# Batched 512x512 products on eight cores: the gathered matrices staged by output tiles instead of contraction chunks

## The chip, the cores and the metric

One Trainium2 chip, 8 cores. Each core runs the same program on 4 of the 32 batch elements. The metric is the device time of the slowest core in microseconds, for one launch.

## The reference

Inputs: `x` (32, 512, 512) float32, `itok_B_1_98` (32 integers from 1 to 98) and the table `L0_cond_T` (100, 512, 512) float32. What is computed:

```python
Tb = T[fwd_steps - 1]
x = x + jnp.einsum('bij,bjk->bik', Tb, x)
```

So y[b] = x[b] + T[tok[b] - 1] @ x[b], in float32. The kernel adds 1 to the diagonal of T where it wants the added x for free, since (T + I) x = x + T x.

## The kernel before

**Tiles.** Each matrix lies in SBUF as 128 partitions by 4 chunks by 512. Batch elements 0 to 2 are done plainly, the fourth (LAST) by Strassen's seven block products. Each float32 value is split in two float32r parts: `high` is a cast (ScalarE), `low` is the value minus high (VectorE). A product is three matmuls: T high by x high, T low by x high, T high by x low. A matmul streams 128x512 of x against a 128x128 weight of T and adds to one PSUM bank; `y_sum0` and `y_sum1` hold 4 banks each, and the batch elements take turns.

**T.** GpSimd gathers T[b] from the table in DRAM with indirect transfers, in pieces whose chunks `PIECES` (L45) lists: 1, 1, 2 for b = 0; 2, 2 for b = 1; 4 for b = 2 and 3. Before the change, chunk c of T is contraction chunk c: 128 values of j on the partitions, all 512 output rows i in the free dimension. Each gather, when issued, adds one to `gather_begun`.

**x.** SP issues the loads of x (L160 to L166). The first pair of x[0]'s chunks goes at once; the others wait for `gather_begun` at 2, 3, 4, 6 and 7, so that they come after certain gathers. Stores of finished elements follow on the same queue (L169).

**TensorE (L205 to L246).** 18 matmuls on zeros warm it up. Then for each element the loop runs over contraction chunks c outside and output tiles m inside, so that a chunk of T and a chunk of x give 12 matmuls: 4 of both high parts (L221 or L238), 4 of T's low part (L225 or L242), 4 of x's low part (L222 or L246). It waits for `x_high_ready`, `t_high_ready`, `t_low_ready` and `x_low_ready` by counts, each just ahead of the four matmuls that need it. For chunk 0 of element 0 the order is pairs of L221 and L222, one pair for each tile, then the four of L225. All four tiles of an element end with its last chunk. The seven block products follow (L268 to L272).

**ScalarE and VectorE** work through lists written out by hand. ScalarE: `cast_x` (L283), `cast_t` (L289, L306), `copy_y` of elements 1 and 2 (L310), block operands (L314, L317). The first piece of T[0] is cast in two parts, 128 and 384 columns (L296, L298). VectorE: `cut_x` (L363), `cut_t` (L369), `add_one` on T's diagonal (L375), `add_x` of element 0 (L381), sums and cuts for Strassen (L385 to L395), results (L453 to L466).

The loops that set TensorE's order:

```python
for c in range(TILES):
...
    for m in range(TILES):
        nc.tensor.matmul(tile(b, m), t_high[s][:, c, columns(m)], x_high[s][:, c],
                         start=(c == 0), stop=False)
```

## Time and profile before

| | |
|---|---|
| median of 2 runs | 61.51 us |
| the two runs | 60.83 and 62.2 us |
| profiled run | 60.83 us |
| span of its slowest core (core 3) | 59.3 us |
| spans of the 8 cores | 58.0 to 59.3 us |
| DMA | 12.64 MB, mean 213 GB/s |

The span runs from the first to the last instruction of a core; the run's own time is longer by what lies around it. PE is TensorE (PEld its weight loads), DVE VectorE, ACT ScalarE, POOL GpSimd, SP the queue that issues x. PEclk is the granted TensorE clock as a share of 2.4 GHz. A name such as `y_sum` stands for all its buffers. "<-" behind a row names what ended the idle time before it. Lines with an L are those of the kernel before.

### The profile page before, as it was taken

Reading aid. Unit: us, or ns where it says so; the run is one execution under the profiler, and the core shown is the slowest. Engines: PE = TensorE matmul, PEld = TensorE weight load, DVE = VectorE, ACT = ScalarE, POOL = GpSimd, SP = SyncE. Lnnn points to the kernel's source line nnn. Section 1 sums busy time; section 2 is a strip of 40 time slices with the busy share of each in tenths; the row PEclk is TensorE's granted clock in tenths of the full one; section 3 lists DMA queues with packets and bytes.
Section 4 is the critical chain, followed back from the end, with each engine's and each line's share of the span. In section 5 each row is a group of like instructions: output and inputs, shape, how many; then the busy total and the mean of one; then the engine's idle time right before and its main releaser. Section 6 shows DMA issues by size and latency. Waiting matters only on the chain.

```text
span 59.3 us, 771 instructions; the slowest of 8 cores (58.0 to 59.3 us)
## 1 busy us (share of the span) xinstructions
PE 53.7 (91%) x246; PEld 42.4 (72%) x246; DVE 37.8 (64%) x73; ACT 27.8 (47%) x51; POOL 8.0 (13%) x14
## 2 busy tenths in 40 slices
PE   0999959849999999999999999999999999999920
PEld 0333327538888888888888888888888999999810
DVE  1030084044483995299999999999996006999730
ACT  2700470083433913730299996699980069003000
POOL 2028888781000000000000000000000000000000
PEclk9999999999998888888888888888889999999999
DMA  0566679999999998999999956920000000492882
GB/s 0 24 75 232 183 129 221 236 278 324 308 301 318 346 348 279 382 365 315 326 326 415 415 227 254 387 83 0 0 0 0 0 11 0 177 431 100 308 307 98
DMA packets 3188, 12.64 MB, mean 213 GB/s; under 512 B 496, under 2 KB 752, under 8 KB 2288
## 3 DMA queue, kind: packets, MB, share of 16 engines
q1 hardware_dynamic: 2160, 8.26, 40.0%
q0 software_dynamic: 880, 4.19, 24.0%
q10 hardware_dynamic: 144, 0.13, 0.6%
q8 instruction: 2, 0.03, 0.2%
q14 instruction: 2, 0.02, 0.1%
HBM read 8.39 MB, written 4.19 MB: 212 GB/s over the span
## 4 chain that ended last, share of the span: by engine, by line
PE 74%; DMA 15%; POOL 2%; DVE 2%; issue 1%; ACT 1%
PE y_sum L238 19%; PE y_sum L246 19%; PE y_sum L242 19%; DMA t_in<-table,index 11%; PE y_sum L268 6%; PE y_sum L272 6%; PE y_sum L270 6%; DMA token<-tokens 4%; POOL t_in L188 2%; ACT t_high L289 1%; DVE t_in L466 1%; DVE index L405 0%; DVE bounded L402 0%; DVE wrap L404 0%
## 5 line engine op out<-in xcount | busy, mean ns | idle before, releaser
L238 PE MATMUL y_sum<-x_high,t_high 128*128 128x512 f32 x44 | 13.1, 425 | 1.0 <-ACT t_high L289 1.0
L242 PE MATMUL y_sum<-x_high,t_low 128*128 128x512 f32 x44 | 13.0, 422 | 0.0
L246 PE MATMUL y_sum<-x_low,t_high 128*128 128x512 f32 x44 | 13.0, 422 | 0.0
L363 DVE TENSOR_TENSOR x_low<-x_in,x_high 128x512 fp32r<-128x512 f32 x12 | 8.2, 692 | 5.6 <-ACT x_high L283 5.5
L369 DVE TENSOR_TENSOR t_low<-t_in,t_high 128x512 fp32r<-128x512 f32 x12 | 8.3, 688 | 5.1 <-ACT t_high L289 3.8
L238 PEld LDWEIGHTS y_sum<-x_high,t_high 128*128 128x128 f32 x44 | 9.2, 211 | 3.2 <-issue 1.4
L242 PEld LDWEIGHTS y_sum<-x_high,t_low 128*128 128x128 f32 x44 | 9.2, 210 | 1.9
L246 PEld LDWEIGHTS y_sum<-x_low,t_high 128*128 128x128 f32 x44 | 9.3, 210 | 1.9
L283 ACT CAST x_high<-x_in 128x512 fp32r<-128x512 f32 x12 | 7.3, 617 | 6.5 <-DMA x_in<-x 6.5
L306 ACT CAST t_high<-t_in 128x512 fp32r<-128x512 f32 x8 | 4.9, 617 | 6.6 <-DVE t_in L375 6.6
L268 PE MATMUL y_sum<-x_high,t_low 128*128 128x256 f32 x28 | 8.0, 285 | 0.0
L205 PE MATMUL y_sum<-zeros 128*128 128x512 bf16 x18 | 6.7, 553 | 1.4 <-DVE zeros L398 1.4
L270 PE MATMUL y_sum<-x_low,t_high 128*128 128x256 f32 x28 | 7.9, 283 | 0.0
L272 PE MATMUL y_sum<-x_high,t_high 128*128 128x256 f32 x28 | 7.9, 283 | 0.0
L188 POOL DMA_INDIRECT t_in<-table,index x7 | 7.1, 1020 | 4.5 <-DVE index L405 2.9
L205 PEld LDWEIGHTS y_sum<-zeros 128*128 128x128 bf16 x18 | 2.3, 132 | 5.3 <-issue 3.5
L268 PEld LDWEIGHTS y_sum<-x_high,t_low 128*128 128x128 f32 x28 | 5.4, 191 | 0.2 <-issue 0.2
L270 PEld LDWEIGHTS y_sum<-x_low,t_high 128*128 128x128 f32 x28 | 5.4, 192 | 0.0
L272 PEld LDWEIGHTS y_sum<-x_high,t_high 128*128 128x128 f32 x28 | 5.4, 192 | 0.0
L310 ACT COPY x_in<-y_sum 128x512 f32<-128x512 f32 x8 | 4.1, 596 | 0.0
L289 ACT CAST t_high<-t_in 128x512 fp32r<-128x512 f32 x3 | 1.9, 619 | 4.0 <-DMA t_in<-table,index 4.0
L375 DVE TENSOR_TENSOR t_in<-t_in,eye 128x128 f32<-128x128 f32 x12 | 2.8, 289 | 0.7 <-DMA t_in<-table,index 0.7
(43 smaller groups left out, 41.9 us busy)
## 6 DMA issues: line engine op xcount, KB each, us to landing
out<-x_in SPq DMA_DIRECT2D x3, 1024.0 KB, 4.0
x_in<-x SPq DMA_DIRECT2D x2, 1024.0 KB, 19.5
x_in<-x SPq DMA_DIRECT2D x3, 512.0 KB, 9.8
out<-t_in SPq DMA_DIRECT2D x3, 256.0 KB, 2.1
x_in<-x SPq DMA_DIRECT2D x2, 256.0 KB, 7.1
out<-t_in SPq DMA_DIRECT2D x1, 128.0 KB, 1.8
out<-t_in ACTq DMA_DIRECT2D x1, 128.0 KB, 1.8
t_in<-table,index POOLq DMA_INDIRECT x7, 10.4
```

The source lines that it names most:

```text
L188: gather = pool.indirect_dma_start(t_in[b][:, c:c + chunks].rearrange("p c n -> p (c n)"), None, table, bass.IndirectOffsetOnAxis(ap=index ...
L205: warm = nc.tensor.matmul(y_sum[1][:, 0].rearrange("p (r n) -> p r n", r=N // P), zeros[:], zeros[:].unsqueeze(1).broadcast_to([P, N // P, ...
L238: nc.tensor.matmul(tile(b, m), t_high[s][:, c, columns(m)], x_high[s][:, c], start=(c == 0), stop=False)
L242: nc.tensor.matmul(tile(b, m), t_low[s][:, c, columns(m)], x_high[s][:, c], start=False, stop=False)
L246: last = nc.tensor.matmul(tile(b, m), t_high[s][:, c, columns(m)], x_low[s][:, c], start=False, stop=(c == TILES - 1))
L268: nc.tensor.matmul(bank(i)[:, m], low, right_high[k][:, c], start=(first and c == 0 and (m == 0 or i == 2)), stop=False, skip_group_check= ...
L270: nc.tensor.matmul(bank(i)[:, m], high, right_low[k][:, c], start=False, stop=False, skip_group_check=True)
L272: last = nc.tensor.matmul(bank(i)[:, m], high, right_high[k][:, c], start=False, stop=True, skip_group_check=True)
L283: cast = nc.scalar.copy(x_high[b % SLOTS][:, c], x_in[b][:, c])
L306: nc.scalar.copy(t_high[b % SLOTS][:, c], t_in[b][:, c])._wait_ge(one_added, ones_before(b) + c + 1).then_inc(t_high_ready, 1)
L363: nc.vector.tensor_tensor(x_low[s][:, c], x_in[b][:, c], x_high[s][:, c].bitcast(F32), ALU.subtract)._wait_ge(x_high_ready, b * TILES + c ...
L369: nc.vector.tensor_tensor(t_low[s][:, c], t_in[b][:, c], t_high[s][:, c].bitcast(F32), ALU.subtract)._wait_ge(t_high_ready, b * TILES + c ...
```

## The change

T's table is laid out on the host so that chunk m of T[b] is output tile m: 128 output rows i, all 512 values of j as four blocks of 128. The weights of tile m and contraction chunk c are `t_high[:, m, columns(c)]`; the diagonal block of `add_one` has the same place as before, and the block products of the last element take their left operand with the two indices swapped.

TensorE's loops are turned around: for each tile m and then for each chunk c, both high parts, then x's low part, then T's low part. Tiles 0 and 1 of element 0 are done over chunks 0 and 1 of x[0] first (6 matmuls each) and over chunks 2 and 3 after that. `product_ready` rises tile by tile. A tile waits for t_high and t_low before its first matmul (only tile 0 of element 0 has the low part's wait between).

x[0]'s chunks 2 and 3 are one transfer, issued when the first gather has been issued; x[1]'s first pair waits for the third gather instead of the fourth. T[2] comes in two gathers of two tiles. The lists of ScalarE and VectorE follow the new order.

The diff, cut to its core:

```diff
-PIECES = {0: (1, 1, 2), 1: (2, 2), 2: (4,), 3: (4,)}
+PIECES = {0: (1, 1, 2), 1: (2, 2), 2: (2, 2), 3: (4,)}
...
-        value = {f"A{i + 1}{j + 1}": t_in[LAST][:, corner[j], half[i]] for i in range(2) for j in range(2)}
+        value = {f"A{i + 1}{j + 1}": t_in[LAST][:, corner[i], half[j]] for i in range(2) for j in range(2)}
...
-            sp.dma_start(x_in[0][:, 2], x[0, :, 2])._wait_ge(gather_begun, 2).then_inc(x_loaded[0, 2], 16)
-            sp.dma_start(x_in[0][:, 3], x[0, :, 3])._wait_ge(gather_begun, 3).then_inc(x_loaded[0, 3], 16)
-            sp.dma_start(x_in[1][:, 0:2], x[1, :, 0:2])._wait_ge(gather_begun, 4).then_inc(x_loaded[1, 0], 16)
+            sp.dma_start(x_in[0][:, 2:4], x[0, :, 2:4])._wait_ge(gather_begun, 1).then_inc(x_loaded[0, 2], 16)
+            sp.dma_start(x_in[1][:, 0:2], x[1, :, 0:2])._wait_ge(gather_begun, 3).then_inc(x_loaded[1, 0], 16)
...
                 return slice(m * P, (m + 1) * P)
-            pe.wait_ge(x_low_ready, 1)
-            for tiles in (range(1), range(1, TILES)):
-                pe.wait_ge(t_high_ready, 1 + (tiles[0] > 0))
-                for m in tiles:
-                    nc.tensor.matmul(tile(0, m), t_high[0][:, 0, columns(m)], x_high[0][:, 0], start=True, stop=False)
-                    nc.tensor.matmul(tile(0, m), t_high[0][:, 0, columns(m)], x_low[0][:, 0], start=False, stop=False)
+            def high_high(b, m, c):
+                s = b % SLOTS
+                nc.tensor.matmul(tile(b, m), t_high[s][:, m, columns(c)], x_high[s][:, c], start=(c == 0), stop=False)
+            def high_low(b, m, c):
+                s = b % SLOTS
+                nc.tensor.matmul(tile(b, m), t_high[s][:, m, columns(c)], x_low[s][:, c], start=False, stop=False)
+            def low_high(b, m, c):
+                s = b % SLOTS
+                product = nc.tensor.matmul(tile(b, m), t_low[s][:, m, columns(c)], x_high[s][:, c],
+                                           start=False, stop=(c == TILES - 1))
+                if c == TILES - 1:
+                    product.then_inc(product_ready, 1)
+            for c in range(2):
+                pe.wait_ge(x_low_ready, c + 1)
+                pe.wait_ge(t_high_ready, c + 1)
+                high_high(0, 0, c)
+                high_low(0, 0, c)
             pe.wait_ge(t_low_ready, 1)
-            for m in range(TILES):
-                nc.tensor.matmul(tile(0, m), t_low[0][:, 0, columns(m)], x_high[0][:, 0], start=False, stop=False)
+            for c in range(2):
+                low_high(0, 0, c)
+            pe.wait_ge(t_high_ready, 3)
+            pe.wait_ge(t_low_ready, 2)
+            for c in range(2):
+                high_high(0, 1, c)
+                high_low(0, 1, c)
+                low_high(0, 1, c)
+            for m in range(2):
+                for c in range(2, TILES):
+                    if m == 0:
+                        pe.wait_ge(x_high_ready, c + 1)
+                        pe.wait_ge(x_low_ready, c + 1)
+                    high_high(0, m, c)
+                    high_low(0, m, c)
+                    low_high(0, m, c)
             for b in range(LAST):
-                s = b % SLOTS
-                for c in range(TILES):
-                    if b == 0 and c == 0:
+                for m in range(TILES):
+                    if b == 0 and m < 2:
                         continue
-                    chunk = b * TILES + c + 1
-                    pe.wait_ge(x_high_ready, chunk)
-                    pe.wait_ge(t_high_ready, chunk + 1)
-                    for m in range(TILES):
-                        if c == 0 and b >= BANKS:
-                            pe.wait_ge(y_ready[b - BANKS], m + 1)
-                        nc.tensor.matmul(tile(b, m), t_high[s][:, c, columns(m)], x_high[s][:, c],
-                                         start=(c == 0), stop=False)
-                    pe.wait_ge(t_low_ready, chunk)
-                    for m in range(TILES):
-                        nc.tensor.matmul(tile(b, m), t_low[s][:, c, columns(m)], x_high[s][:, c],
-                                         start=False, stop=False)
-                    pe.wait_ge(x_low_ready, chunk)
-                    for m in range(TILES):
-                        last = nc.tensor.matmul(tile(b, m), t_high[s][:, c, columns(m)], x_low[s][:, c],
-                                                start=False, stop=(c == TILES - 1))
-                        if c == TILES - 1:
-                            last.then_inc(product_ready, 1)
+                    tiles = b * TILES + m + 1
+                    if b >= BANKS:
+                        pe.wait_ge(y_ready[b - BANKS], m + 1)
+                    pe.wait_ge(t_high_ready, tiles + 1)
+                    pe.wait_ge(t_low_ready, tiles)
+                    for c in range(TILES):
+                        if m == 0:
+                            pe.wait_ge(x_high_ready, b * TILES + c + 1)
+                            pe.wait_ge(x_low_ready, b * TILES + c + 1)
+                        high_high(b, m, c)
+                        high_low(b, m, c)
+                        low_high(b, m, c)
             for k, (_, _, i, first) in enumerate(PRODUCTS):
                 pe.wait_ge(left_low_ready, k + 1)
...
-                        high = left_high[k][:, c, columns(m)]
-                        low = left_low[k][:, c, columns(m)]
+                        high = left_high[k][:, m, columns(c)]
+                        low = left_low[k][:, m, columns(c)]
...
+            cast_x(0, 3, None)
-            cast_x(0, 3, x_loaded[0, 3])
...
             def cast_right(k, name, ready, value_of_ready):
                 nc.scalar.copy(right_high[k], value[name])._wait_ge(ready, value_of_ready).then_inc(right_high_ready, 1)
+            cast_x(1, 0, x_loaded[1, 0])
+            cast_x(1, 1, None)
             cast_t_with_one(1, 0)
-            cast_x(1, 0, x_loaded[1, 0])
-            cast_t_with_one(1, 1)
-            cast_x(1, 1, None)
-            cast_t_with_one(1, 2)
             cast_x(1, 2, x_loaded[1, 2])
-            cast_t_with_one(1, 3)
             cast_x(1, 3, None)
+            for m in range(1, TILES):
+                cast_t_with_one(1, m)
+            copy_y(1, 0)
+            copy_y(1, 1)
+            cast_x(2, 0, x_loaded[2, 0])
             cast_t_with_one(2, 0)
-            cast_x(2, 0, x_loaded[2, 0])
             for c in range(1, TILES):
-                cast_t_with_one(2, c)
                 cast_x(2, c, None)
-            for m in range(TILES):
-                copy_y(1, m)
+            for m in range(1, TILES):
+                cast_t_with_one(2, m)
+            copy_y(1, 2)
+            copy_y(1, 3)
+            copy_y(2, 0)
             cast_left(0, "A11", one_added, ones_before(LAST) + 2)
             cast_right(0, "B11", x_loaded[3, 0], 16)
...
-            def add_one(b, c, loaded):
-                diagonal = t_in[b][:, c, c * P:(c + 1) * P]
+            def add_one(b, m, loaded):
+                diagonal = t_in[b][:, m, m * P:(m + 1) * P]
...
             cut_t(0, 1)
             for c in range(2, TILES):
                 cut_x(0, c)
-                cut_t(0, c)
+            for m in range(2, TILES):
+                cut_t(0, m)
+            add_x(0, 0)
+            add_x(0, 1)
             dve.wait_ge(eye_ready, 1)
+            cut_x(1, 0)
+            cut_x(1, 1)
             add_one(1, 0, t_loaded[1][0])
             add_one(1, 1, None)
             cut_t(1, 0)
-            cut_x(1, 0)
+            cut_x(1, 2)
+            cut_x(1, 3)
             cut_t(1, 1)
-            cut_x(1, 1)
+            add_x(0, 2)
+            add_x(0, 3)
             add_one(1, 2, t_loaded[1][1])
             add_one(1, 3, None)
             cut_t(1, 2)
-            cut_x(1, 2)
-            for m in range(TILES):
-                add_x(0, m)
             cut_t(1, 3)
-            cut_x(1, 3)
             add_one(2, 0, t_loaded[2][0])
+            add_one(2, 1, None)
+            cut_x(2, 0)
+            cut_t(2, 0)
             for c in range(1, TILES):
-                add_one(2, c, None)
-            for c in range(TILES):
-                cut_t(2, c)
                 cut_x(2, c)
+            cut_t(2, 1)
+            add_one(2, 2, t_loaded[2][1])
+            add_one(2, 3, None)
+            cut_t(2, 2)
+            cut_t(2, 3)
             add_one(LAST, 0, t_loaded[LAST][0])
             for c in range(1, TILES):
...
-    table = np.asarray(L0_cond_T).reshape(K, P, TILES, P, TILES).transpose(3, 0, 4, 2, 1)
+    table = np.asarray(L0_cond_T).reshape(K, P, TILES, P, TILES).transpose(3, 0, 2, 4, 1)
```

On TensorE's queue, at the start of element 0. Before (the four pairs of chunk 0, of which the last heads the rows, then the low part, then chunk 1); "0" behind a name is element 0's buffer:

```order
L221 MATMUL y_sum0<-x_high0,t_high0 128x512
L222 MATMUL y_sum0<-x_low0,t_high0 128x512
L225 MATMUL y_sum0<-x_high0,t_low0 128x512 [waits t_low_ready]
L225 MATMUL y_sum0<-x_high0,t_low0 128x512 x3
L238 MATMUL y_sum0<-x_high0,t_high0 128x512 [waits x_high_ready,t_high_ready]
L238 MATMUL y_sum0<-x_high0,t_high0 128x512 x3
L242 MATMUL y_sum0<-x_high0,t_low0 128x512 [waits t_low_ready]
L242 MATMUL y_sum0<-x_high0,t_low0 128x512 x3
L246 MATMUL y_sum0<-x_low0,t_high0 128x512 [waits x_low_ready]
L246 MATMUL y_sum0<-x_low0,t_high0 128x512 x3
```

Now (tile 0 over chunk 1, its low part, tile 1 over chunks 0 and 1, then tile 0 over chunk 2 with the wait for x's second pair; ahead of them stands the pair of tile 0 over chunk 0):

```order
L217 MATMUL y_sum0<-x_high0,t_high0 128x512 [waits x_low_ready,t_high_ready]
L221 MATMUL y_sum0<-x_low0,t_high0 128x512
L225 MATMUL y_sum0<-x_high0,t_low0 128x512 [waits t_low_ready]
L225 MATMUL y_sum0<-x_high0,t_low0 128x512
L217 MATMUL y_sum0<-x_high0,t_high0 128x512 [waits t_high_ready,t_low_ready]
L221 MATMUL y_sum0<-x_low0,t_high0 128x512
L225 MATMUL y_sum0<-x_high0,t_low0 128x512
L217 MATMUL y_sum0<-x_high0,t_high0 128x512
L221 MATMUL y_sum0<-x_low0,t_high0 128x512
L225 MATMUL y_sum0<-x_high0,t_low0 128x512
L217 MATMUL y_sum0<-x_high0,t_high0 128x512 [waits x_high_ready,x_low_ready]
```

Six matmuls instead of twelve stand between the first piece's waits and those of the second piece, and the second piece's wait names t_low as well as t_high, ahead of its first matmul.

On VectorE's queue, from the end of element 0's cuts to element 1's. Before:

```order
L363 TENSOR_TENSOR x_low0<-x_in0,x_high0 128x512 [waits x_high_ready]
L369 TENSOR_TENSOR t_low0<-t_in0,t_high0 128x512 [waits t_high_ready]
L375 TENSOR_TENSOR t_in1<-t_in1,eye 128x128 [waits eye_ready,t_loaded1_0]
L375 TENSOR_TENSOR t_in1<-t_in1,eye 128x128
L369 TENSOR_TENSOR t_low1<-t_in1,t_high1 128x512 [waits t_high_ready]
L363 TENSOR_TENSOR x_low1<-x_in1,x_high1 128x512 [waits x_high_ready]
L369 TENSOR_TENSOR t_low1<-t_in1,t_high1 128x512 [waits t_high_ready]
L363 TENSOR_TENSOR x_low1<-x_in1,x_high1 128x512 [waits x_high_ready]
L375 TENSOR_TENSOR t_in1<-t_in1,eye 128x128 [waits t_loaded1_1]
```

Now:

```order
L385 TENSOR_TENSOR x_low0<-x_in0,x_high0 128x512 [waits x_high_ready] x2
L391 TENSOR_TENSOR t_low0<-t_in0,t_high0 128x512 [waits t_high_ready] x2
L403 TENSOR_TENSOR x_in0<-y_sum0,x_in0 128x512 [waits product_ready] x2
L385 TENSOR_TENSOR x_low1<-x_in1,x_high1 128x512 [waits eye_ready,x_high_ready]
L385 TENSOR_TENSOR x_low1<-x_in1,x_high1 128x512 [waits x_high_ready]
L397 TENSOR_TENSOR t_in1<-t_in1,eye 128x128 [waits t_loaded1_0]
L397 TENSOR_TENSOR t_in1<-t_in1,eye 128x128
L391 TENSOR_TENSOR t_low1<-t_in1,t_high1 128x512 [waits t_high_ready]
L385 TENSOR_TENSOR x_low1<-x_in1,x_high1 128x512 [waits x_high_ready] x2
L391 TENSOR_TENSOR t_low1<-t_in1,t_high1 128x512 [waits t_high_ready]
```

Two of the adds of element 0's result (y_sum0 into x_in0) moved ahead of all cuts and diagonal adds of element 1; before, all four stood behind three of its T cuts.

On SP's queue, the loads of x. Before:

```order
L161 DMA x_in0<-x 128x512 [waits gather_begun]
L162 DMA x_in0<-x 128x512 [waits gather_begun]
L163 DMA x_in1<-x 128x1024 [waits gather_begun]
L164 DMA x_in1<-x 128x1024
L165 DMA x_in2<-x 128x2048 [waits gather_begun]
L166 DMA x_in3<-x 128x2048 [waits gather_begun]
```

Now:

```order
L161 DMA x_in0<-x 128x1024 [waits gather_begun]
L162 DMA x_in1<-x 128x1024 [waits gather_begun]
L163 DMA x_in1<-x 128x1024
L164 DMA x_in2<-x 128x2048 [waits gather_begun]
L165 DMA x_in3<-x 128x2048 [waits gather_begun]
```

The two narrow transfers of x[0] became one wide one, and the waits for gathers moved from 2, 3, 4, 6, 7 to 1, 3, 6, 7.

## Rows read from the trace of the kernel before

**Rows 1.** The page: head, busy time of TensorE, its granted clock in 40 slices

```profile
span 59.3 us, 771 instructions; the slowest of 8 cores (58.0 to 59.3 us)
...
PE 53.7 (91%) x246; PEld 42.4 (72%) x246; DVE 37.8 (64%) x73; ACT 27.8 (47%) x51; POOL 8.0 (13%) x14
...
PEclk9999999999998888888888888888889999999999
```

**Rows 2.** The chain of work that ended last, core 3: start us, us, what

```profile
5.58 6.35 DMA t_in<-table,index
...
11.95 0.63 ACT t_high L289
...
12.71 1.16 PE y_sum L238 x4
13.87 0.91 PE y_sum L242 x4
...
19.43 1.05 PE y_sum L242 x4
...
56.75 0.42 DVE t_in L466
```

**Rows 3.** Timeline of core 3, 8.6 to 12.8 us: start, length, engine, line

```profile
8.69 0.47 PE L221 MATMUL y_sum<-x_high,t_high 128*128 128x512 f32 x1 [0.61 <-ACT t_high L296]
...
8.99 0.40 PE L222 MATMUL y_sum<-x_low,t_high 128*128 128x512 f32 x1
...
10.62 1.08 PE L225 MATMUL y_sum<-x_high,t_low 128*128 128x512 f32 x4
...
11.95 0.62 ACT L289 CAST t_high<-t_in 128x512 fp32r<-128x512 f32 x1 [3.00 <-DMA t_in<-table,index]
...
12.60 0.69 DVE L369 TENSOR_TENSOR t_low<-t_in,t_high 128x512 fp32r<-128x512 f32 x1 [2.92 <-ACT t_high L289]
...
12.71 1.16 PE L238 MATMUL y_sum<-x_high,t_high 128*128 128x512 f32 x4 [1.02 <-ACT t_high L289]
12.74 0.62 ACT L283 CAST x_high<-x_in 128x512 fp32r<-128x512 f32 x1 [0.17 <-DMA x_in<-x]
```

**Rows 4.** ScalarE timeline of cores 5, 2 and 6: the second piece's cast

```profile
9.70 0.62 ACT L289 CAST t_high<-t_in 128x512 fp32r<-128x512 f32 x1 [1.38 <-DMA t_in<-table,index]
...
10.36 0.62 ACT L289 CAST t_high<-t_in 128x512 fp32r<-128x512 f32 x1 [2.36 <-DMA t_in<-table,index]
...
12.06 0.62 ACT L289 CAST t_high<-t_in 128x512 fp32r<-128x512 f32 x1 [3.43 <-DMA t_in<-table,index]
```

**Rows 5.** Windows of core 3: stretch, length, PE busy, PEclk, DMA share, GB/s

```profile
11.00:13.00 2.00, 0.98 (x5) 1.00 0.94 266
```

**Rows 6.** DMA queue q1 (x) of core 3, 5 to 6 us, then 9.5 to 10

```profile
q1 hardware_dynamic: 81, 0.30, 74.9%
...
q1 hardware_dynamic: 46, 0.08, 75.3%
```

**Rows 7.** Windows of core 5 around its last matmul, columns as rows 5

```profile
55.00:56.00 1.00, 0.33 (x3) 1.00 0.83 305
...
57.50:58.00 0.50, 0.00 (x0) 0.73 0.00 0
```

**Rows 8.** Warm-up weight loads in the timeline, core 3 (two rows), core 1 (one)

```profile
6.49 0.15 PEld L205 LDWEIGHTS y_sum<-zeros 128*128 128x128 bf16 x1 [0.28 <-issue]
...
6.83 0.75 PEld L205 LDWEIGHTS y_sum<-zeros 128*128 128x128 bf16 x4 [0.20 <-issue]
...
4.34 2.04 PEld L205 LDWEIGHTS y_sum<-zeros 128*128 128x128 bf16 x10 [0.27 <-issue]
```

**Rows 9.** ScalarE timeline of core 3: the cast of x[1]'s third chunk

```profile
24.11 0.62 ACT L283 CAST x_high<-x_in 128x512 fp32r<-128x512 f32 x1 [1.36 <-DMA x_in<-x]
```

**Rows 10.** Waits of core 3: who waited for whom, us in total, times, longest

```profile
DVE product L453 <- PE y_sum L272: 4.0, 1, 4.0
...
PE y_sum L238 <- ACT t_high L289: 1.0, 1, 1.0
...
PE y_sum L221 <- ACT t_high L296: 0.6, 1, 0.6
```

More of the change, by code:

```diff
@@ L96, in build_program @@
         x_loaded = {(b, c): sem(f"x_loaded{b}_{c}")
-                    for b, c in ((0, 0), (0, 2), (0, 3), (1, 0), (1, 2), (2, 0), (3, 0))}
+                    for b, c in ((0, 0), (0, 2), (1, 0), (1, 2), (2, 0), (3, 0))}
         t_loaded = [[sem(f"t_loaded{b}_{i}") for i in range(len(PIECES[b]))] for b in range(BC)]
@@ L352, in _ @@
             nc.scalar.copy(product_1[:], bank(0))._wait_ge(block_product_ready, 1).then_inc(product_1_ready, 1)
-            for m in range(TILES):
+            for m in range(1, TILES):
                 copy_y(2, m)
@@ L424, in _ @@
             cut_t(1, 2)
-            cut_x(1, 2)
-            for m in range(TILES):
-                add_x(0, m)
             cut_t(1, 3)
-            cut_x(1, 3)
             add_one(2, 0, t_loaded[2][0])
+            add_one(2, 1, None)
+            cut_x(2, 0)
+            cut_t(2, 0)
             for c in range(1, TILES):
-                add_one(2, c, None)
-            for c in range(TILES):
-                cut_t(2, c)
                 cut_x(2, c)
+            cut_t(2, 1)
[3 more added lines that the diff above has]
+            cut_t(2, 3)
             add_one(LAST, 0, t_loaded[LAST][0])
```

## The prediction

> **What bounds the kernel now.** First the head of the page [rows 1]: the cores end between 58.0 and 59.3 us, and core 3 ends last, so its trace is read. The profiled run took 60.83 us, 1.53 us more than that span; that rest I keep. The median of the two runs shown is 61.51 us, 0.7 us above the profiled one, and a difference of about 2% is what a measurement of this kernel can tell.
>
> TensorE is busy 91% of that span, and its granted clock is full, then about 0.8 through the middle, then full again. Next the chain of work that ended last [rows 2]: the first gathers hold it until 11.95 us, one ScalarE cast follows, and from 12.71 us to the last VectorE add at 56.75 us it is TensorE alone. In full clock four matmuls of 512 columns take 0.91 us (0.2275 each), at the lower clock 1.05 us (0.2625 each). So whatever delays TensorE in its first microseconds goes to the end one for one, and what comes later has to beat a full queue of matmuls.
>
> Last the timeline of the start [rows 3]. The first matmul on real data starts at 8.69 us, and the 12 that T[0]'s first piece and x chunk 0 allow are issued by 11.5 us. The second piece lands at 11.95 us, its cast (0.62 us) is ready at 12.57 us, and TensorE goes on at 12.71 us with t_high alone; t_low is made beside it (VectorE, 12.60 us). The pause is 1.0 us. The same cast begins at 9.70 us on core 5, at 10.36 us on core 2 and at 12.06 us on core 6 [rows 4], the other cores in between. The landing of the second piece is the uncertain thing.
>
> **The change, part by part.**
>
> *The order of T.* A piece of T[0] is now an output tile with all its contraction chunks, not a contraction chunk with all its output tiles. The first piece and x[0]'s first pair feed 2 chunks by 3 products, 6 matmuls, where before they fed 12. Then TensorE stops until the second piece. Those 6 matmuls are done after the pause: 6 x 0.2275 = 1.37 us.
>
> *A wait for t_low.* Tile 1 waits for t_high and t_low of the second piece before its first matmul; before, three other groups of four covered t_low. Cast 11.95 to 12.57, cut 12.60 to 13.29, a handover of some 0.08 us: 13.37 us, against 12.71. That is 0.66 us. Behind this wait stands everything else on TensorE's queue.
>
> *The second pair of x[0].* It is one transfer of 512 KB issued when the first gather has been issued, some 1.2 us before the 256 KB that went first. TensorE needs it after tile 1, at about 14.9 us; with half the bytes and later it was cast at 12.74 us before [rows 3], and two casts and two cuts of 0.6 to 0.7 us follow it beside tile 1, so it is no bound. What it does to the second T piece is the question. Above: 256 KB more ahead of it at the 266 GB/s of that stretch [rows 5] is 1.0 us later. Below: the 9.70 us of core 5 [rows 4], 2.25 us earlier. I take 0.2 us later, nearest to core 3's own row, since the wider rows of x need fewer packets. From 5 to 6 us, 81 packets of the wide first pair with 0.30 MB took 74.9% of 16 engines, 12.0 / 81 = 0.148 us each; from 9.5 to 10 us, 46 narrow ones with 0.08 MB took 75.3%, 6.0 / 46 = 0.131 us each [rows 6]. A byte costs about half in the wide form.
>
> The Trainium skill (DMA: Bandwidth & Descriptors, "Queues, rings and completion order") says that a DMA engine takes the queues in turns, packet by packet. By that rule each of the 8 packets that an engine moves for the second piece waits behind one of x of the wide instead of the narrow kind, 8 x 0.017 = 0.14 us, and the sum would be the same within 0.1 us.
>
> *The same bank in a row.* All 12 matmuls of a tile now add to one PSUM bank. The pairs of before that did so went at (10.62 - 8.99) / 7 = 0.233 us, against 0.2275 [rows 2, 3], 5 ns more. At the lower clock the array itself takes longer and I expect nothing. Some 20 to 50 matmuls at full clock give 0.1 to 0.3 us; I take 0.1. Below nothing it can't go, as both forms stream the same 512 columns.
>
> *The pause and the clock.* With the above, TensorE's 6 matmuls end near 10.4 us and it goes on at 13.6 us: a pause of 3.2 us, where it was 1.0. In the 1.0 us pause the granted clock stayed full [rows 5]. After the last matmul of all it fell to half, on core 5 between 57.5 and 58.0 us (0.73 over that half microsecond, thus at 57.7), the last matmul ending at 55.3 [rows 7]: 2.4 us of rest. The new pause is longer than that rest, so I expect it to fall here too, and the matmuls behind it run at 1.2 GHz for a while. How long: the warm-up matmuls, which begin at 1.4 us, go 0.427 us apart (512 columns at 1.2 GHz) until 4.3 us on core 1 and until 6.5 us on core 3; behind that come ten weight loads in 2.04 us and four in 0.75 [rows 8]. At 0.427 for 0.2275 each microsecond of that loses 0.47 us, so 2.9 us lose 1.4 and 5.1 us lose 2.4. I take 1.4; the ends are 0 and 2.4.
>
> The Trainium skill (TensorE: Matmul & The Clock Gate, "HAM oscillation — how this bites in real kernels") says that bursts of matmuls shorter than the wait for the next transfer bring the half clock back at each such wait. This burst is 1.5 us and the wait 3.2 us; by the rule the term stands, without it the sum is 1.4 us less.
>
> *DVE and ACT order.* The adds of tiles 0 and 1 now stand before VectorE's cuts of x[1]: they wait for TensorE's 24th matmul (17.5 to 19 us), then 2 adds, 2 cuts and one cut more at 0.69, a cast at 0.62 and 2 small adds, about 4.6 us, until T[1]'s first tile is ready; TensorE arrives after 24 more matmuls, 5.5 to 6.3 us. Covered by some 1 us; without that cover the excess counts in full. x[1]'s second pair, landed at 24.11 us before [rows 9], is issued 1.2 us earlier and needed (cut) at some 25.5 us: covered. ScalarE's copy of batch 1's second tile stands before the casts of batch 2: it waits until 24 matmuls into batch 1, and the copy, 5 casts and a cut (some 4.4 us) follow against 24 matmuls at 0.2625 = 6.3 us: covered. In the last stage VectorE waited 4.0 us for TensorE [rows 10], so it has that to spare. Cost 0.
>
> *T[2] in two pairs* adds one gather on GpSimd, and shifts T[3] and the eye by 1.2 us; all are needed much later: 0. The corner swap of the last batch has the same shapes: 0.
>
> Sum: 0.2 + 1.37 + 0.66 + 0.1 + 1.4 = 3.7 us on 60.83, 64.5 us, 4.9% above the median shown. Without the clock term 63.1 us.
>
> **The rivals.** *A. The clock stays full.* The pause is no longer than 3.2 us and cores differ in where their clock changes; but the slowest of eight counts, and cores 3 and 6 both have the late piece [rows 2, 4]. 63.1 us, slower by 2.6%.
>
> *B. Not slower: the second piece lands early.* The early transfer of x uses DMA time that lay idle near 7 us, and the second piece then has the queue more for itself, as on core 5. The break-even is where landing + 0.65 + 0.77 + 1.37 = 12.71, at 9.9 us; below 11.1 us on all cores, and with a pause too short for the clock, the time is within 2%. At 9.7 us everywhere: 60.6 us. Against it: more bytes of x stand beside that piece than before, and seven cores of eight had it at 10.36 us or later [rows 4].
>
> *C. A second stall.* The half clock lasts as long as on core 3's warm-up (1.0 us more), or the second piece is 1.0 us late (0.8 more), or x[1]'s second pair comes late. 64.5 + 1.0 to 1.8: 65.5 to 66.3 us.
>
> *D. The pause is hidden anyway*, since DMA and not TensorE sets the later pace: the second and third pieces would make TensorE wait before as well. Against it speaks the list of waits, where the 1.0 us is TensorE's only one for data behind the first piece [rows 10]. With half of the added 2.3 us hidden so and no fall of the clock it is 62.0 us.
>
> **How the numbers follow.** Forecast 0.50, A 0.25, C 0.13, B 0.07, D 0.05. The range from 62.5 to 66.3 us holds the forecast, A and nearly all of C. 2% above the median shown is 62.7 us. Slower: 0.50 + 0.25 + 0.13 = 0.88, all but a little of it sure to be above that line. B and D give 0.12; of B 0.03 is given to faster by over 2%, the rest with D, 0.09, lies within it.
>
> **What would show it.** Right: 6 matmuls, then a pause near 3 us that ends about 1.4 us after the second piece's landing, matmuls 0.43 us apart behind it on core 3, 4 or 6 and a granted clock of 0.5 there; then no pause until the last product. Wrong: the second piece landing before 11 us; matmuls 0.23 us apart right behind the pause; waits of TensorE for x[1] or T[1]; a last stage that waits for ScalarE.

## The result and the profile after

The kernel after takes 65.11 us (median of 14 runs, 64.42 to 66.39), the kernel before on the same chip 60.95 us (12 runs, 60.42 to 62.2). The medians stand as 1.068 to 1 and lie 4.2 us apart; over the executions that can be compared the ratio is 1.078, 95% interval 1.071 to 1.085. Every execution of after was slower than every one of before. The profiled run of after took 64.54 us with a span of 63.0, so 1.5 us lie around it, as before.

On the three chips of the experiments the granted clock of 0.81 came only in some executions, whichever kernel ran, and such executions took some 2 to 6 us longer, so that a ratio is given only where enough executions were free of it, and over those alone, while the medians are over all.

The head of the page (the rows of PE and of the granted clock answer to [rows 1]):

```profile
span 63.0 us, 770 instructions; the slowest of 8 cores (59.5 to 63.0 us)
PE 54.4 (86%) x246; PEld 43.5 (69%) x246; DVE 37.9 (60%) x73; ACT 27.4 (44%) x51; POOL 9.9 (16%) x15
PEclk9999999855999888888888999999888888888999
```

TensorE has nearly the work it had, in a longer span. The clock row shows two things that [rows 1] has not: a hole of 5s at the start, and a second stretch of 8s near the end.

The chain of work that ended last, on core 4 (start, duration, what), to be read beside [rows 2]:

```profile
3.97 7.20 DMA t_in<-table,index
11.19 0.30 ACT t_high L316
...
11.90 1.08 issue
12.98 0.62 ACT t_high L309
13.63 0.70 DVE t_low L391
14.47 0.77 PE y_sum L217
```

The chain stands on the first gather, 7.20 us from issue to landing, and then on the second piece: the 1.08 us of "issue" end with that piece's cast, which by the kernel waits for its landing. Both kernels have core 4, so its two traces are compared. This is its chain before, at the same place:

```profile
7.88 0.31 ACT t_high L296
...
8.33 0.47 PE y_sum L221
...
10.41 0.91 PE y_sum L225 x4
11.32 1.41 issue
12.73 0.47 PE y_sum L238
```

The first piece comes 3.3 us later (11.19 against 7.88). The second comes 1.0 us later (cast at 12.98; before at 11.97). Core 4 is near the worst here: on cores 0 to 7 the second cast moved by -0.5, 1.2, 0.3, 0.5, 1.0, 0.9, 0.7 and -0.2 us. TensorE stands 4.3 us before its first real matmul and only 0.3 us between the tiles, as its timeline says (in brackets the idle time before and what ended it; [rows 3] are those of before):

```profile
5.15 0.33 SPq L161 DMA_DIRECT2D x_in<-x  x1
11.63 0.47 PE L217 MATMUL y_sum<-x_high,t_high 128*128 128x512 f32 x1 [4.33 <-ACT t_high L316]
13.63 0.69 DVE L391 TENSOR_TENSOR t_low<-t_in,t_high 128x512 fp32r<-128x512 f32 x1 [1.00 <-ACT t_high L309]
14.47 0.77 PE L217 MATMUL y_sum<-x_high,t_high 128*128 128x512 f32 x1 [0.27 <-DVE t_low L391]
```

On the eight cores the first cast begins at 7.91 to 11.27 us, where before it was 7.29 to 8.24. How far the piece is delayed varies by core; the three worst (3, 4, 6) are the three slowest spans.

Core 4's windows (us, TensorE's busy time and matmuls in them, granted clock, DMA share, GB/s) show the clock:

```profile
11.50:14.00 2.50, 2.37 (x6) 0.60 0.96 315
14.00:15.00 1.00, 0.73 (x2) 0.50 1.04 299
15.00:20.00 5.00, 5.00 (x22) 0.96 0.98 316
20.00:34.00 14.00, 14.00 (x55) 0.81 0.99 329
...
44.00:50.00 6.00, 6.00 (x28) 0.81 0.00 0
49.15:60.39 11.24, 11.23 (x85) 0.83 0.36 141
```

Behind the rest of 4.3 us the clock is at 1.2 GHz, until some 15.4 us (the 0.96 of the third row is 0.4 us at half clock). Tile 0's matmuls run in it, but they are done before the second piece is ready anyway; only 14.47 to 15.4 us costs time here. Core 7 paid more: its first piece landed early (cast 7.91), its rest of 1.94 us lay between the tiles, and most of the half clock fell on the full queue behind it:

```profile
13.00:14.00 1.00, 1.00 (x4) 0.50 0.91 262
14.00:16.00 2.00, 2.00 (x7) 0.50 0.99 305
```

The 4.3 us of core 4 (58.7 to 63.0) come out as: tile 1 resumes 1.74 us later (14.47 against 12.73); six matmuls fewer are behind TensorE, 1.37; some 0.9 us of matmuls at half clock lose half of it, 0.4. The 0.81 clock held 21.0 us on this core before and twice 15.2 now. In it a 512-column matmul loses 0.035 of 0.2625 us [rows 2], a share of 0.133. The last stage of 256-column matmuls loses less: it took 11.23 us, most of it at 0.81 (last row above), against 10.44 at full clock, by this window of core 4 before:

```profile
45.69:56.14 10.45, 10.44 (x85) 1.00 0.39 154
```

15.2 x 0.133 for the first stretch, 5.3 x 0.133 for the second until the last stage, and 0.8 in it make 3.5 us; before it was 21.0 x 0.133 = 2.8, so 0.7 more. Together 4.2, an estimate from these rows, beside the 4.3 measured.

From core 4's list of waits, the two of TensorE on data (none is for x[1] or T[1]) and that of the last stage:

```profile
PE y_sum L217 <- ACT t_high L316: 4.3, 1, 4.3
DVE product L483 <- PE y_sum L292: 3.3, 1, 3.3
PE y_sum L217 <- DVE t_low L391: 0.3, 1, 0.3
```

VectorE still waits 3.3 us for TensorE at the end, where it was 4.0 [rows 10].

### The profile page after: what moved, and what is told of

Same layout as the page of the kernel before. It is cut to its first block, busy times and chain, and to the rows that moved or that the text cites. A ratio compares the mean times of both kernels' runs of the same rounds, so it can differ in the third digit from the quotient of the medians.

```text
span 63.0 us, 770 instructions; the slowest of 8 cores (59.5 to 63.0 us)
## 1 busy us (share of the span) xinstructions
PE 54.4 (86%) x246; PEld 43.5 (69%) x246; DVE 37.9 (60%) x73; ACT 27.4 (44%) x51; POOL 9.9 (16%) x15
## 4 chain that ended last, share of the span: by engine, by line
PE 73%; DMA 15%; issue 3%; DVE 3%; ACT 2%
PE y_sum L217 19%; PE y_sum L221 18%; PE y_sum L225 18%; DMA t_in<-table,index 11%; PE y_sum L292 6%; PE y_sum L290 6%; PE y_sum L288 6%; DMA token<-tokens 3%; DVE t_low L391 1%; ACT t_high L309 1%; DVE t_in L496 1%; ACT t_high L318 1%; ACT t_high L316 0%; DVE index L427 0%; DVE bounded L424 0%
## 5 line engine op out<-in xcount | busy, mean ns | idle before, releaser
L217 PE MATMUL y_sum<-x_high,t_high 128*128 128x512 f32 x48 | 20.5, 427 | 4.6 <-ACT t_high L316 4.3
L221 PE MATMUL y_sum<-x_low,t_high 128*128 128x512 f32 x48 | 20.5, 426 | 0.0
L225 PE MATMUL y_sum<-x_high,t_low 128*128 128x512 f32 x48 | 20.1, 423 | 0.0
L217 PEld LDWEIGHTS y_sum<-x_high,t_high 128*128 128x128 f32 x48 | 10.0, 209 | 7.9 <-issue 5.8
L225 PEld LDWEIGHTS y_sum<-x_high,t_low 128*128 128x128 f32 x48 | 10.2, 213 | 2.2
L221 PEld LDWEIGHTS y_sum<-x_low,t_high 128*128 128x128 f32 x48 | 10.1, 210 | 1.9
L187 POOL DMA_INDIRECT t_in<-table,index x8 | 9.0, 1130 | 4.9 <-DVE index L427 2.8
L326 ACT CAST t_high<-t_in 128x512 fp32r<-128x512 f32 x8 | 4.8, 619 | 7.4 <-DVE t_in L397 7.4
L204 PE MATMUL y_sum<-zeros 128*128 128x512 bf16 x18 | 5.9, 503 | 1.4 <-DVE zeros L420 1.4
L288 PEld LDWEIGHTS y_sum<-x_high,t_low 128*128 128x128 f32 x28 | 6.1, 217 | 0.0
L290 PEld LDWEIGHTS y_sum<-x_low,t_high 128*128 128x128 f32 x28 | 6.1, 217 | 0.0
L292 PEld LDWEIGHTS y_sum<-x_high,t_high 128*128 128x128 f32 x28 | 6.1, 217 | 0.0
L403 DVE TENSOR_TENSOR x_in<-y_sum,x_in 128x512 f32<-128x512 f32 x4 | 2.8, 690 | 0.9 <-PE y_sum L225 0.9
## 6 DMA issues: line engine op xcount, KB each, us to landing
t_in<-table,index POOLq DMA_INDIRECT x8, 15.4
```

The costliest lines, as they stand in the source:

```text
L187: gather = pool.indirect_dma_start(t_in[b][:, c:c + chunks].rearrange("p c n -> p (c n)"), None, table, bass.IndirectOffsetOnAxis(ap=index ...
L204: warm = nc.tensor.matmul(y_sum[1][:, 0].rearrange("p (r n) -> p r n", r=N // P), zeros[:], zeros[:].unsqueeze(1).broadcast_to([P, N // P, ...
L217: nc.tensor.matmul(tile(b, m), t_high[s][:, m, columns(c)], x_high[s][:, c], start=(c == 0), stop=False)
L221: nc.tensor.matmul(tile(b, m), t_high[s][:, m, columns(c)], x_low[s][:, c], start=False, stop=False)
L225: product = nc.tensor.matmul(tile(b, m), t_low[s][:, m, columns(c)], x_high[s][:, c], start=False, stop=(c == TILES - 1))
L288: nc.tensor.matmul(bank(i)[:, m], low, right_high[k][:, c], start=(first and c == 0 and (m == 0 or i == 2)), stop=False, skip_group_check= ...
```

## The experiments

The theory to test (E, the early pair): x[0]'s second pair, issued some 1.2 us earlier, delays T[0]'s *first* piece, and the rest before the first matmul and its half clock follow from that. Its rival (T): the order by tiles costs the time by itself, whatever x does (six matmuls fewer behind TensorE, the wait for t_low, and a rest between the tiles that lets the clock fall). The first four runs below were on one chip, the next four on a second, the last three on a third; where the 0.81 clock is absent the kernel before is some 3 us faster on them than in the comparison, so each run is read against the kernel before beside it, and the times that the expectations of the first four give are too high by about as much. The kernel before had its median at 58.18 us beside the first four runs and at 57.79 us beside the last three; beside the four in between it was 62.75 us, with the 0.81 clock in most runs (one without: 57.28), and no ratio is given there.

**The pair at the second gather.** The change otherwise whole.

```diff
-x[0, :, 2:4])._wait_ge(gather_begun, 1)
+x[0, :, 2:4])._wait_ge(gather_begun, 2)
```

> The changed kernel with x[0]'s second pair (512 KB) waiting for the second gather instead of the first. Theory E (the early transfer costs): T[0]'s first piece is cast at 8 to 8.5 us again instead of 9.3 to 11.3, TensorE's first pause goes, the half clock in it too, the second piece is back at 12 us or earlier on the late cores, and the time falls by 1 to 2 us, to 63 to 64 us. Theory T (the tile order alone costs: 6 matmuls fewer at the pause and the wait for t_low): the second piece stays where it is (12.5 to 13.0 us on the late cores), and the time stays within 0.5 us of 65.1.

Measured: the first casts begin at 7.25 to 8.13 us on all cores, as in the kernel before. The time is 61.83 us (four runs, 61.41 to 64.69; no interval). So E holds for what delays the first piece, and the rival holds too: the rest has moved between tiles 0 and 1, 2.6 to 3.9 us on every core, as the prediction had drawn it. The clock fell on seven of eight cores. Core 1, the one without, ends at 58.0 us; core 4, whose tile 1 started 0.18 us sooner (12.87 against 13.05), at 59.0. Windows of core 1, then of core 4:

```profile
12.00:14.00 2.00, 0.95 (x4) 1.00 0.78 238
14.00:18.00 4.00, 3.75 (x17) 1.00 0.98 317
```

```profile
12.00:14.00 2.00, 1.13 (x4) 0.85 1.01 281
14.00:18.00 4.00, 4.00 (x14) 0.65 0.98 282
```

By this pair of cores a fall of 3.4 us behind the pause costs 1.2 us (1.0 in the span, 0.18 in the start), or 1.4 with the 0.25 us that core 1 stands idle in its second row. Cores 3 and 7, with 6.8 us of it, end at 59.7 and 59.8 from starts at 12.55 and 12.28: 2.2 and 2.6 us.

**x's loads as before.** The rest of the change whole.

```diff
-x_in[0][:, 2:4], x[0, :, 2:4])._wait_ge(gather_begun, 1)
-x_in[1][:, 0:2], x[1, :, 0:2])._wait_ge(gather_begun, 3)
+x_in[0][:, 2], x[0, :, 2])._wait_ge(gather_begun, 2)
+x_in[0][:, 3], x[0, :, 3])._wait_ge(gather_begun, 3)
+x_in[1][:, 0:2], x[1, :, 0:2])._wait_ge(gather_begun, 4)
```

> The changed kernel with the loads of x exactly as before (x[0]'s chunks 2 and 3 apart at gathers 2 and 3, x[1] at gather 4). Both pieces of T[0] should land as before (8.2 and about 12.0 us on the late cores). Theory E alone: 61 to 61.5 us. Theory T: tile 1 starts near 13.4 us with 138 matmuls left where the kernel before had 132 at 12.7: 2.0 us more than before, 63.0 us, and 64.4 us if the clock falls to half in the pause of some 3 us.

Measured: 62.49 us, ratio 1.065 (1.043 to 1.086; two of its four executions, 61.17 and 62.01 us). The pieces land as before (7.35 to 8.22 and 9.9 to 11.63), a rest of 1.7 to 2.8 us stands between the tiles, and the clock falls on six cores. The order by tiles, with the falls of the clock that go with it, is slower with x untouched. Core 4 kept its clock but stopped again, 1.95 us ahead of the second pair's last chunk (15.79 us): TensorE now wants both chunks within 0.7 us of each other.

**The early pair alone, on the kernel before.**

```diff
-x_in[0][:, 2], x[0, :, 2])._wait_ge(gather_begun, 2)
-x_in[0][:, 3], x[0, :, 3])._wait_ge(gather_begun, 3)
-x_in[1][:, 0:2], x[1, :, 0:2])._wait_ge(gather_begun, 4)
+x_in[0][:, 2:4], x[0, :, 2:4])._wait_ge(gather_begun, 1)
+x_in[1][:, 0:2], x[1, :, 0:2])._wait_ge(gather_begun, 3)
```

> The kernel before with x[0]'s second pair as one transfer at the first gather and x[1]'s first pair at the third; T and the loops untouched. Theory E: the first piece is cast at 9.3 to 11.3 us, the first matmul starts near 11.6 us on the late cores, 144 matmuls from there are 1.65 us more than 132 from 12.71, and the half clock after a rest of 4 us adds up to 1.6 us: 62.6 to 64.2 us. Theory T: within 1 us of the kernel before.

Measured: 62.69 us, ratio 1.053 (1.031 to 1.075). The first cast begins at 8.54 to 10.71 us with none of the new order in the kernel. Core 3's timeline:

```profile
4.87 0.33 SPq L161 DMA_DIRECT2D x_in<-x  x1
10.67 0.30 ACT L295 CAST t_high<-t_in 128x128 fp32r<-128x128 f32 x1 [3.06 <-DMA t_in<-table,index]
11.11 0.48 PE L220 MATMUL y_sum<-x_high,t_high 128*128 128x512 f32 x1 [3.58 <-ACT t_high L295]
```

That the early pair delays the first piece is shown by adding as well as by taking away. What it costs in time is less sure than the ratio looks, since only two of the six executions (60.46 and 61.32 us) stand behind that. The profiled run had the 0.81 clock on cores 4 and 5 (62.1 and 61.0 us); of the others those with the first matmul at 11.05 to 11.15 us ended at 57.6 (clock full) to 58.5 us (fallen). Core 0, with its first matmul at 9.27 us, ended later, at 58.8: its TensorE stopped 1.92 us at 20.4 us, since T[1]'s first piece landed only at 20.6, and its clock fell behind that. So a part of the time comes from later transfers, and this kernel also issues x[1]'s first pair a gather earlier.

**A longer warm-up.** The change whole, `WARM_MATMULS` 36 for 18, so that matmuls on zeros fill the rest ahead of the first piece.

> The changed kernel with 36 warm-up matmuls instead of 18, so that TensorE works through the first pause (they end near 11.2 us, before the first piece's cast on the late cores). If the half clock in the pause costs: 0.3 us less on cores like core 4, where only the last 0.5 us of it lay on real work that nothing else held up, and up to 1.7 us less on cores like core 7; the time falls by 0.3 to 1 us, to 64.1 to 64.8 us. If the clock costs nothing on the slowest core: 65.1 us within 0.3.

Measured: 60.30 us (60.23 to 60.34), ratio 1.042 (1.034 to 1.051). The clock is full everywhere; the late data and the order by tiles are left:

```profile
core 1: 58.7 us, clock 1.000
...
core 4: 57.3 us, clock 1.000
```

On core 1, the slowest, the first piece is cast at 11.10 us, the second at 12.85, and tile 1 starts at 14.34: the delay of the data without any cost of the clock. On cores 0, 2, 4 and 6 the longer warm-up itself held up the first real matmul, which begins 1.2 to 1.9 us behind the cast instead of 0.4; they end at 57.0 to 57.5 us, so this set no time.

**The change again, unmodified**, on the second chip of the experiments.

> The changed kernel as it is, once more, beside the others of this call, as their anchor. Between 3.5 and 4.5 us above the kernel before of this call: the late first piece (11 us on the late cores), a rest of 4 us, the clock at half behind it. If on this chip the clock is not held at 0.81 in the middle, both are some 3 us faster than in the first comparison and the difference stays near 4 us or falls by the 1 us that the longer 0.81 stretches cost there.

Measured: 63.82 us (62.56 to 65.64). The profiled run, 62.67 us, has no 0.81 clock at all, and is 5.4 us above the one run of the kernel before beside it that had none either (57.28), more than the 3.5 to 4.5 us expected. Two of its cores show both prices side by side. First core 6 (tile 1 from 14.68 us, span 61.0), then core 3 (12.46 us, span 56.8):

```profile
15.00:17.00 2.00, 2.00 (x6) 0.50 0.95 320
```

```profile
15.00:17.00 2.00, 2.00 (x10) 1.00 1.08 324
```

Of the 4.2 us between the two, 2.2 are the later start and 2.0 the half clock. The longer warm-up (60.30) is 2.3 us below the two executions free of 0.81 (62.56 and 62.67), but it ran on another chip, and its slowest core had tile 1 0.34 us sooner (14.34 against 14.68), which leaves the same 2.0 us for the clock. The expectation of the longer warm-up had only 0.3 to 1 us for it.

The Trainium skill (TensorE: Matmul & The Clock Gate, "HAM oscillation — how this bites in real kernels") says that a wait for a transfer after a short burst leaves the next burst in the slow clock. These runs agree in the main: the fall stood behind rests of 1.7 to 4.5 us, though not behind every one. In the five kernels that fill the rest it is gone on 39 of 40 cores of the profiled runs, and on 155 of 160 cores over all their executions; the one seen in a trace stands behind another rest, of 2.76 us for x.

**Matmuls on zeros between the tiles**, x's loads as before. The twelve fillers stand ahead of tile 1 and write a bank of `y_sum1`, which element 1's first matmul clears.

```diff
+for _ in range(FILLERS):   # 12
+    nc.tensor.matmul(y_sum[1][:, 0]..., zeros[:], ..., start=True, stop=True)
 pe.wait_ge(t_high_ready, 3)
```

> a2 (the changed kernel with x loaded as before) with 12 matmuls on zeros, as the warm-up's, between tile 0 and tile 1 of element 0, written to a bank that is not in use. They end before the second piece's low part is ready (12.5 to 13.4 us) and hide in the pause. Clock theory: the half clock goes on every core, the spans of a2 (58.0 to 61.4 us) come together, and what is left is the tile order alone, 6 x 0.2275 = 1.37 us and 0.66 us for the wait: 2.0 us above the kernel before at full clock (57.5 to 58.2), 59.5 to 60.2 us, 1.5 to 2 us less than a2. If the clock is not what a2 lost: 62.5 us as a2, or more.

Measured: 61.22 us (60.97 to 64.41); in the profiled run the spans are 57.8 to 59.4 and the clock is full everywhere. The clock behaved as expected, the time was over a microsecond above what I had put down. What I had missed is in core 1's timeline, ScalarE then TensorE: the second pair's last chunk of x comes too late for tile 0's second half.

```profile
14.81 0.62 ACT L308 CAST x_high<-x_in 128x512 fp32r<-128x512 f32 x1 [2.31 <-DMA x_in<-x]
16.30 0.47 PE L219 MATMUL y_sum<-x_high,t_high 128*128 128x512 f32 x1 [1.35 <-DVE x_low L390]
```

The stop is there on all eight cores (1.0 to 1.8 us). So x[0]'s second half does have to come earlier in this order; the change's earlier transfer answers a real need, at a price that is paid ahead of it.

**The same, and the t_high matmuls of tile 1 ahead of the wait for t_low.**

```diff
-pe.wait_ge(t_low_ready, 2)
 for c in range(2):
     high_high(0, 1, c)
     high_low(0, 1, c)
+pe.wait_ge(t_low_ready, 2)
+for c in range(2):
     low_high(0, 1, c)
```

> c2 with tile 1's four matmuls on t_high ahead of the wait for t_low. If that wait costs the 0.66 us of the prediction: 0.6 to 0.7 us less than c2. If it is hidden (by x's second pair or the third piece): the same as c2 within 0.2 us.

Measured: 62.49 us (61.19 to 62.99). Seven cores end at 57.8 to 59.0 us, with the same stop for x (0.6 to 1.5 us); core 1 stopped 2.76 us for it, had its clock fall behind that and ended at 61.3. This tells nothing of the wait for t_low: x's chunk comes last either way.

**The pair at the second gather, on the kernel before.** As the early pair alone, with `gather_begun` 2 for the pair, and x[1] as it was.

> The kernel before with x[0]'s second pair as one transfer at the second gather, all else as before. Theory W (wide rows are cheaper and the second gather is late enough): both pieces of T[0] land as before or earlier, the pause of 1.0 us shrinks, and the time is 0 to 0.7 us below the kernel before. Theory E carried on (any 512 KB of x beside T[0] holds its pieces up): the second piece lands 0.3 to 1 us later, the time is 0.3 to 1 us above.

Measured: 57.98 us (57.54 to 63.86), which is that of the kernel before (57.2 to 58.3 us where its clock stayed full). The wide form of the transfer costs nothing here; the second pieces are cast at 10.05 to 12.47 us. What holds the first piece up is the issue 1.2 us earlier: the early pair alone differs from this kernel also in x[1], but so does the changed kernel with its pair at the second gather, and there the first piece was on time.

**The pair at the second gather, with fillers, in the changed kernel.** This takes away both the early transfer and the half clock, and leaves the order by tiles, with the lists of ScalarE and VectorE that follow it, x[1]'s pair a gather earlier and T[2] in two pieces.

> a1 (the changed kernel, x[0]'s second pair at the second gather) with the 12 zero matmuls between tiles 0 and 1. The pair lands in time for chunks 2 and 3, so c2's third stop (1.0 to 1.7 us, for x's chunk 3) is not there, and the clock stays full. Left are the tile order's two terms and what the second piece loses: tile 1 starts at its cast + 1.4 us, near 13.6 us on the late cores, the slowest span is 13.6 + 138 x 0.2275 + 10.1 + 2.8 = 58.0 us and the time 59.5 us where the clock is not held at 0.81: 1.5 us or more below a1's 61.4, 2.0 us above the kernel before. If the half clock was not a1's loss: 61.4 us.

Measured: 59.84 us (59.52 to 60.07), ratio 1.035 (1.027 to 1.044), full clock on all cores. This is the price of the order: 2.05 us, 1.6 to 2.5 by the interval. The sum had 1.37 + 0.66 = 2.03 for it; that the two agree to 0.02 us is closer than the measurement can tell. Core 2's second piece, on ScalarE, and tile 1's first matmul:

```profile
12.03 0.62 ACT L313 CAST t_high<-t_in 128x512 fp32r<-128x512 f32 x1 [3.93 <-DMA t_in<-table,index]
13.52 0.47 PE L218 MATMUL y_sum<-x_high,t_high 128*128 128x512 f32 x1 [1.24 <-ACT t_high L313]
```

**The same, t_high first in tile 1.**

> d1 with tile 1's four matmuls on t_high ahead of the wait for t_low. If the wait costs what was forecast: tile 1 begins 0.6 to 0.7 us earlier after its piece and the time is 0.6 us below d1. If it is covered (as between c2 and c3, where x's chunk 3 came last): no difference.

Measured: 60.19 us (59.59 to 60.91), not the 0.6 us less that were expected. On core 2 tile 1 now starts 0.76 us behind the cast, where it was 1.49:

```profile
11.70 0.62 ACT L314 CAST t_high<-t_in 128x512 fp32r<-128x512 f32 x1 [3.59 <-DMA t_in<-table,index]
12.46 0.47 PE L218 MATMUL y_sum<-x_high,t_high 128*128 128x512 f32 x1 [0.17 <-issue]
```

The wait for t_low is 0.73 us there. In the profiled run seven cores end at 56.7 to 57.5 us; with the wait ahead of all of tile 1 the seven fastest ended at 56.4 to 58.2. The slowest, core 0, ends at 58.0 because it waits 1.19 us for x's second pair, so the time does not show the gain.

**The pair at the third gather, on the kernel before.** It asks whether a later x lets the second T piece through sooner.

> The kernel before with x[0]'s second pair as one transfer at the third gather (some 1.2 us later than in b2). Theory E carried to its other side (what stands beside T[0]'s pieces sets when they land): the second piece has the queues to itself until about 9.5 us and lands at 10 to 10.5 us, the pause of 1.0 us goes, and the time is 0.5 to 1 us below the kernel before, if x's chunk 2 is there by 13.5 us. If the second piece's landing is set by its own queue: no difference to b2, the kernel before within 0.5 us.

Measured: 61.90 us, ratio 1.066 (1.055 to 1.078). It does: the second piece is cast at 8.95 to 10.13 us. But the expected gain did not come, as x's pair is then late. On core 0:

```profile
15.65 0.62 ACT L282 CAST x_high<-x_in 128x512 fp32r<-128x512 f32 x1 [5.63 <-DMA x_in<-x]
16.93 1.62 PE L237 MATMUL y_sum<-x_high,t_high 128*128 128x512 f32 x3 [2.94 <-ACT t_high L288]
```

and the clock falls on six cores. Each of the three places for x's second pair holds up something: the first gather's piece, the second's, or the pair itself; on the kernel before, the second gather is the one that costs nothing. No kernel here beats the one before.

## Why the prediction came out as it did

The time (65.1 for 64.5 us) and the direction are right, and the picture of where it goes is wrong in one step above all.

**The failed step is the second pair of x[0].** The prediction asked only "what it does to the second T piece", took 0.2 us, and left the first piece at 8.24 us. Measured on core 4: the first piece came 3.3 us later and the second 1.0 us (0.5 on core 3, whose row the forecast took; -0.5 to 1.2 over the eight). The 1.0 is the term of the sum, since tile 1's start is the cast and what follows it: 11.97 + 0.76 = 12.73 before, 12.98 + 1.49 = 14.47 after; of the 1.74 us between them 1.01 are the landing and 0.73 the wait for t_low. The 3.3 us of the first piece cost nothing directly, but they put the rest of TensorE in another place. In the experiments the landing term is smaller, and uncertain: the change with a longer warm-up and the one with the pair at the second gather and fillers, both at full clock, are 60.30 - 59.84 = 0.46 us apart, but on two chips, and only 0.1 us apart when each is taken against the kernel before beside it (60.30 - 58.18 = 2.12, 59.84 - 57.79 = 2.05).

The trace of before held the question. [rows 6] has the DMA from 5 to 6 and from 9.5 to 10 us and leaves out the time between, where the first gather's packets move. Core 4 after, from 6 to 7 and from 8 to 10 us (packets, MB, share of 16 engines; q0 carries the gathers, q1 x):

```profile
q0 software_dynamic: 5, 0.02, 31.8%
q1 hardware_dynamic: 4, 0.00, 0.2%
...
q1 hardware_dynamic: 115, 0.43, 54.6%
q0 software_dynamic: 71, 0.24, 36.4%
```

The same core before, from 6 to 7 us:

```profile
q0 software_dynamic: 47, 0.18, 76.0%
```

In that microsecond 5 packets of the gathers went for 47, each taking 0.318 x 16 / 5 = 1.02 us for 0.760 x 16 / 47 = 0.26, and x hardly moved either. The other cores fit: 11, 14 and 22 gather packets on cores 1, 3 and 6, whose first piece was late too, but 47 and 60 on cores 0 and 7, which were less or hardly delayed. From 7 to 8 us core 4 moved 16 packets of the gathers and none of x. So up to 8 us it was not the bytes of x's pair that stood in the gather's way; behind that both queues moved, and there they may have. It is the issue at this moment that does it (the experiments show that much); how, no run here shows.

**Six matmuls, 1.37 us, and the wait for t_low, 0.66 us:** right. 2.05 us together (1.6 to 2.5) where the early transfer and the half clock were taken away; 0.73 for the wait by core 2's two timelines. The 1.37 was not measured by itself.

**The same bank in a row, 0.1 us:** not there. At full clock both orders have the same count of matmuls in the same 20 us (5 ns more for each would make two fewer). The kernel before with the pair at the second gather, then the changed one with pair and fillers, core 2 of both:

```profile
20.00:40.00 20.00, 20.00 (x90) 1.00 0.87 315
...
20.00:40.00 20.00, 20.00 (x90) 1.00 0.82 306
```

**The clock, 1.4 us:** right in mechanism and near in size for one stretch of 3.4 us (1.2 to 1.4; 2.0 to 2.6 for one of 6.8), wrong in place on the chip of the comparison. The rest of 3.2 us was to stand between tiles 0 and 1; on cores 1, 3, 4 and 6 it stood ahead of tile 0 (3.9 to 4.5 us), so that a good part of the half clock ran while TensorE would have waited for the second piece anyway. On core 4 some 0.4 us of it cost time. With the pair at the second gather it stood where it had been predicted, on every core.

**Not foreseen:** the two stretches of 0.81, 0.7 us more than the one of before by the rows of core 4. The Trainium skill (TensorE: Matmul & The Clock Gate, "Seeing it yourself") names such a clock as a current limit of a die under dense matmuls and says that it is held while the load lasts. Here it let go for 8.5 us between two equal stretches of 15.2 us, with TensorE busy throughout, so the trace agrees only in part. Cores 4 to 7 had 30.4 us of it for 21.0 to 23.6 before, but cores 0 to 3 had 20.6 to 24.2 for 25.1 to 25.5. That the change brought the second stretch is not shown.

So the forecast was near by luck, because misses offset: on core 4 the landing 0.8 us more and the 0.81 clock 0.7 more, the half clock 1.0 less and the same bank 0.1 less.

**The covers** held: no wait for x[1] or T[1], 3.3 us of slack in the last stage, T[2] in two pieces unseen. Of the rivals, A (clock stays full) is what the warm-up run made by hand: +2.1 us there by its own median of before (60.30 - 58.18), where A had 2.3 above the profiled run. B was refuted: the first piece came later on all cores and the second on six of eight. C came true in part: it named a second piece 1.0 us late, at 0.8 us more than the forecast, and core 4 had that; the longer half clock it named did not come in the comparison's profiled run, but came on four cores when the change was run again. Of a second stop of TensorE the change showed none; that appeared where x's loads were left as before. D was refuted by the kernel with only the order left: its 2.05 us were not hidden. Of the signs the forecast gave, the half clock behind a long rest and the absence of later waits held; the pause near 3 us between the tiles did not, on core 4 it was 0.27 us.

## What to carry to other kernels

A transfer that is moved to an earlier place has to be costed against everything that is in flight at its new place, the first thing needed above all, and not only against what it passed in the old one. Where the order of work is turned so that the first piece of data feeds fewer matmuls, count what is left to run behind each landing: the rest costs its length, and the clock behind it up to 2.6 us more. If the rest can't be avoided, matmuls on zeros in it buy the clock back (about 2 us on the slowest core here).

## What the hardware showed that was not expected

A hardware-queue transfer of 512 KB, issued at 4.7 to 5.3 us, 1.2 us behind the first indirect gather and not 2.4, delayed that gather's landing from between 7.3 and 8.2 us to between 7.9 and 11.3 us (by the casts). The spread is large: core 7 moved by 0.4 us, core 6 by 3.3. On core 4 both queues together moved 9 packets from 6 to 7 us, where 48 had moved.

The half clock held 3.4 or 6.8 us at a time, and the length of a rest did not tell whether it came: core 6 of the kernel before with the early pair rested 3.29 us and kept the full clock, core 6 of the change with x as before rested 1.68 us between the tiles and lost it.

The 0.81 clock kept no fixed pattern: one stretch of 21.0 to 25.5 us on each core of the kernel before, two on each after; of the kernel before on the three other chips it was absent in most or all executions on two and present in six of seven on one.
